# Attention in a macaron layer: the key and value projections trade quarters, and VectorE adds the output into x

## The edit

The value and key projections trade places: keys of u + 2 are projected in the second quarter (i = 1, behind the first product with the values), values of u + 2 in the last one (behind the fourth score tile and the third product). The rounding of keys by ScalarE and their low part by VectorE move to the third quarter, and VectorE's addition of the value bias behind the fourth low part. The scaling on ScalarE, the tile `outp`, the semaphore `scaled` and GpSimd's addition are gone: VectorE multiplies each output tile of 256 columns in its bank by the inverse row sum and adds it into x. VectorE's fourth maximum stands ahead of its fourth low part, as before. The diff below is cut to the core: the loops over units stand with one quarter to a line and without the guards on the first and last units, and those of before by the names that the functions have after (`probs` is the low part of the turned probabilities, `sums` the reciprocal of the row sums).

```diff
-        outp = [m.sb(f"outp{o}", [P, 2, D]) for o in range(2)]
...
         def _(pool):
...
-            def add(u, o):
-                pool.wait_ge(q["scaled"], 2 * u + o + 1)
...
-                pool.tensor_tensor(c["x"][:, i:i + 2, :], c["x"][:, i:i + 2, :], outp[o][:], ALU.add
-                                   ).then_inc(q["x_added"], 1)
-            pool.wait_ge(q["bo_added"], 1)
             for n in range(U):
                 values(n)
-                if n >= 4:
-                    add(n - 4, 1)
-                if n >= 3:
-                    add(n - 3, 0)
...
         def _(pe):
...
             def output(u, o):
                 if 2 * u + o > 0:
-                    pe.wait_ge(q["scaled"], 2 * u + o)
+                    pe.wait_ge(q["x_added"], 2 * u + o)
...
             for u in range(U):
-                for i in range(4):
-                    turn_probs(u, i); scores(u + 1, i)
-                    if i > 0: probs_values(u, i - 1)
-                    if i == 0: output(u - 2, 1); queries(u + 2)
-                    if i == 2: output(u - 1, 0); values(u + 2)
-                    if i == 3: keys(u + 2)
-                probs_values(u, 3)
+                turn_probs(u, 0); scores(u + 1, 0); output(u - 2, 1); queries(u + 2)
+                turn_probs(u, 1); scores(u + 1, 1); probs_values(u, 0); keys(u + 2)
+                turn_probs(u, 2); scores(u + 1, 2); probs_values(u, 1); output(u - 1, 0)
+                turn_probs(u, 3); scores(u + 1, 3); probs_values(u, 2); values(u + 2)
+                probs_values(u, 3)
...
         def _(act):
             for u in range(U):
-                outputs(u - 1)
-                turned_probs(u, 0); values(u + 1); exps(u + 1, 0); scale(u - 2, 1)
-                turned_probs(u, 1); queries(u + 2); exps(u + 1, 1)
-                turned_probs(u, 2); exps(u + 1, 2); scale(u - 1, 0)
-                turned_probs(u, 3); exps(u + 1, 3); keys(u + 2)
+                outputs(u - 1)
+                turned_probs(u, 0); values(u + 1); exps(u + 1, 0)
+                turned_probs(u, 1); queries(u + 2); exps(u + 1, 1)
+                turned_probs(u, 2); keys(u + 2); exps(u + 1, 2)
+                turned_probs(u, 3); exps(u + 1, 3)
...
         def _(dve):
+            def add(u, o):
+                dve.wait_ge(q["out_done"], 2 * u + o + 1)
+                for t in range(2):
+                    i = 2 * o + t
+                    xs = c["x"][:, batch_of(u) * 4 + i, :]
+                    ins = dve.scalar_tensor_tensor(out=xs, in0=b_out[:, t * D:(t + 1) * D],
+                                                   scalar=rinv[:, u % 4, i:i + 1], in1=xs, op0=ALU.mult, op1=ALU.add)
+                ins.then_inc(q["x_added"], 1)
+            def sums(u):
+                if u >= 4:
+                    dve.wait_ge(q["x_added"], 2 * (u - 3))
+                dve.reciprocal(rinv[:, u % 4, :], rsum[:, u % 2, :]).then_inc(q["rinv_ready"], 1)
+                if u == 0:
+                    dve.wait_ge(q["bo_added"], 1)
             for u in range(U):
-                outputs(u - 1)
-                probs(u, 0); maxima(u + 1, 0); sums(u)
-                probs(u, 1); maxima(u + 1, 1); queries(u + 2)
-                probs(u, 2); maxima(u + 1, 2)
-                maxima(u + 1, 3); probs(u, 3); values(u + 2); keys(u + 2)
+                outputs(u - 1)
+                probs(u, 0); maxima(u + 1, 0); sums(u)
+                probs(u, 1); maxima(u + 1, 1); queries(u + 2); add(u - 2, 1)
+                probs(u, 2); maxima(u + 1, 2); keys(u + 2); add(u - 1, 0)
+                maxima(u + 1, 3); probs(u, 3); values(u + 2)
```

More of the change, by code:

```diff
@@ L1082, in attention @@
         sems = ("w_mul w_hi w_ready bo_added s_done nmax_ready exp_done rinv_ready t_done pt_hi pt_lo pv_done "
-                "q_done q_hi q_lo k_done k_hi k_lo v_done v_sum v_hi v_lo o_done o_hi o_lo out_done scaled x_added raw_in")
+                "q_done q_hi q_lo k_done k_hi k_lo v_done v_sum v_hi v_lo o_done o_hi o_lo out_done x_added raw_in")
         q = {n: m.sem(n) for n in sems.split()}
@@ L1162, in _ @@
                                ALU.add).then_inc(q["bo_added"], 1)
-            def add(u, o):
-                pool.wait_ge(q["scaled"], 2 * u + o + 1)
-                if 2 * u + o > 0:
-                    pool.wait_ge(q["x_added"], 2 * u + o)
-                i = batch_of(u) * 4 + 2 * o
-                pool.tensor_tensor(c["x"][:, i:i + 2, :], c["x"][:, i:i + 2, :], outp[o][:], ALU.add
-                                   ).then_inc(q["x_added"], 1)
-            pool.wait_ge(q["bo_added"], 1)
             for n in range(U):
                 values(n)
-                if n >= 4:
-                    add(n - 4, 1)
-                if n >= 3:
-                    add(n - 3, 0)
                 if n % (2 * B) in (3, 4) and pair_of(n) + 1 < PAIRS:
                     weights(pair_of(n) + 1, n % (2 * B) - 3)
[L1180 to L1183, removed]
         @block.tensor
@@ L1272, in _ @@
             for u in range(U):
-                for i in range(4):
[L1274 to L1288, removed]
+                turn_probs(u, 0)
+                if u + 1 < U:
+                    scores(u + 1, 0)
+                if u >= 2:
+                    output(u - 2, 1)
+                if u + 2 < U:
+                    queries(u + 2)
+                turn_probs(u, 1)
+                if u + 1 < U:
+                    scores(u + 1, 1)
+                probs_values(u, 0)
+                if u + 2 < U:
+                    keys(u + 2)
+                turn_probs(u, 2)
+                if u + 1 < U:
+                    scores(u + 1, 2)
+                probs_values(u, 1)
+                if u >= 1:
+                    output(u - 1, 0)
+                turn_probs(u, 3)
+                if u + 1 < U:
+                    scores(u + 1, 3)
+                probs_values(u, 2)
+                if u + 2 < U:
+                    values(u + 2)
                 probs_values(u, 3)
@@ L1336, in outputs @@
                 act.activation(oT[u % 2][0][:], b_o[:], ACT.Copy).then_inc(q["o_hi"], 1)
[L1338 to L1347, removed]
             norm_scalar(act, nb, ns, xT)
@@ L1359, in _ @@
                     outputs(u - 1)
[L1360 to L1373, removed]
+                turned_probs(u, 0)
+                if u + 1 < U:
+                    values(u + 1)
+                    exps(u + 1, 0)
+                turned_probs(u, 1)
+                if u + 2 < U:
+                    queries(u + 2)
+                if u + 1 < U:
+                    exps(u + 1, 1)
+                turned_probs(u, 2)
+                if u + 2 < U:
+                    keys(u + 2)
+                if u + 1 < U:
+                    exps(u + 1, 2)
+                turned_probs(u, 3)
+                if u + 1 < U:
+                    exps(u + 1, 3)
             outputs(U - 1)
-            scale(U - 2, 1)
-            for o in range(2):
-                scale(U - 1, o)
         @block.vector
@@ L1408, in maxima, with probs, queries, keys @@
                                   accum_out=nmax[:, u % 2, i:i + 1]).then_inc(q["nmax_ready"], 1)
+            def add(u, o):
[6 more added lines that the diff above has]
+                ins.then_inc(q["x_added"], 1)
             def outputs(u):
                 low(oT[u % 2][0][:], b_o[:], oT[u % 2][1][:], "o_hi", u + 1, "o_lo")
+            def probs(u, i):
+                low(prT[i % 2][0][:], b_t[i % 2][:], prT[i % 2][1][:], "pt_hi", 4 * u + i + 1, "pt_lo")
+            def sums(u):
[4 more added lines that the diff above has]
+                    dve.wait_ge(q["bo_added"], 1)
+            def queries(u):
+                low_biased(qT, b_p[0], "q", "bq", u)
+            def keys(u):
+                low_biased(kT, b_p[1], "k", "bk", u)
             norm_vector(dve, c, nb, ns, xT, False)
             for u in range(2):
-                low_biased(qT, b_p[0], "q", "bq", u)
-                low_biased(kT, b_p[1], "k", "bk", u)
+                queries(u)
+                keys(u)
                 values(u)
@@ L1422, in _ @@
                     outputs(u - 1)
[L1423 to L1439, removed]
+                probs(u, 0)
+                if u + 1 < U:
+                    maxima(u + 1, 0)
+                sums(u)
+                probs(u, 1)
+                if u + 1 < U:
+                    maxima(u + 1, 1)
+                if u + 2 < U:
+                    queries(u + 2)
+                if u >= 2:
+                    add(u - 2, 1)
+                probs(u, 2)
+                if u + 1 < U:
+                    maxima(u + 1, 2)
+                if u + 2 < U:
+                    keys(u + 2)
+                if u >= 1:
+                    add(u - 1, 0)
+                if u + 1 < U:
+                    maxima(u + 1, 3)
+                probs(u, 3)
+                if u + 2 < U:
+                    values(u + 2)
             outputs(U - 1)
+            add(U - 2, 1)
+            for o in range(2):
```

(1 more changed line is left out.)

## What the kernel has to compute

```python
def _L0_attn_ref(x, wq_codes, wq_scales, bq, ...):
    q = _mxfp4_matmul(x, wq_codes, wq_scales) + bq
    k = _mxfp4_matmul(x, wk_codes, wk_scales) + bk
    v = _mxfp4_matmul(x, wv_codes, wv_scales) + bv
    ...
    scores = jnp.einsum('bqhd,bkhd->bhqk', q, k) / jnp.sqrt(jnp.float32(HEAD_DIM))
    attn = jax.nn.softmax(scores, axis=-1)
    out = jnp.einsum('bhqk,bkhd->bqhd', attn, v).reshape(B, S, NUM_HEADS * HEAD_DIM)
    return _mxfp4_matmul(out, wo_codes, wo_scales) + bo

x = x + 0.5 * _L0_ffn_ref(_layernorm(x, axis=-1), ...)
x = x + _L0_attn_ref(_layernorm(x, axis=-1), ...)
x = x + 0.5 * _L0_ffn_ref(_layernorm(x, axis=-1), ...)
```

## The kernel as it stood

| | us |
|---|---|
| median of 3 runs | 1411.84 |
| lowest, highest | 1409.57, 1415.27 |
| the profiled execution: its own time | 1406.95 |
| the profiled execution: its span | 1405.2 |
| TensorE matmul busy | 1185.2 (84%) |
| TensorE weight load busy | 993.1 (71%) |
| VectorE busy | 757.9 (54%) |
| ScalarE busy | 717.6 (51%) |
| GpSimd busy | 517.2 (37%) |

### One profiled run, no edit

How to read it: one execution, slowest core, us unless ns; L and a number is a source line. 1 busy time by engine, 2 the same in 40 slices (tenths; PEclk the granted TensorE clock), 3 DMA queues, 4 the chain that set the end, 5 groups by cost and what they waited for, 6 DMA issues and landing times. The chain is left out here.

```text
span 1405.2 us, 20594 instructions
## 1 busy us (share of the span) xinstructions
PE 1185.2 (84%) x7111; PEld 993.1 (71%) x7113; DVE 757.9 (54%) x1753; ACT 717.6 (51%) x1584; POOL 517.2 (37%) x398
## 2 busy tenths in 40 slices
PE   3687893289999999999999999999999995687883
PEld 2576763168888888888788788888788874566652
DVE  3335557645555555555555555555565553235656
ACT  2222340146666666666666666666666663222440
POOL 2114356344424334433424432532623233114456
PEclk7778896589999999999999999999999997779996
DMA  6801665211101100100200200200100004701855
GB/s 247 298 1 34 198 197 187 64 34 31 35 1 28 36 3 20 42 4 6 56 4 1 60 5 1 60 5 0 31 1 1 1 1 176 258 1 34 249 196 197
DMA packets 96197, 98.56 MB, mean 70 GB/s; under 512 B 42096, under 2 KB 85856, under 8 KB 96096
## 3 DMA queue, kind: packets, MB, share of 16 engines
q1 hardware_dynamic: 88896, 71.05, 16.6%
q10 hardware_dynamic: 4128, 16.78, 2.9%
q0 software_dynamic: 3072, 9.44, 2.0%
HBM read 68.94 MB, written 28.31 MB: 69 GB/s over the span
## 5 line engine op out<-in xcount | busy, mean ns | idle before, releaser
L1384 DVE TENSOR_TENSOR at_prT<-at_b_t,at_prT 128x512 fp32r<-128x512 f32 x256 | 176.3, 689 | 246.1 <-ACT at_prT L1330 240.3
L1323 ACT ACTIVATE at_pr<-at_b_s,at_nmax 128x512 f32<-128x512 f32 x256 | 176.6, 690 | 208.6 <-DVE at_junk L1407 140.6
L1154 POOL TENSOR_TENSOR at_v<-at_vs,at_v 128x512 fp32r<-128x512 f32 x64 | 82.8, 1294 | 504.0 <-ACT at_v L1315 503.9
L1407 DVE TENSOR_SCALAR_CACHE_REDUCE at_junk<-at_b_s 128x512 bf16<-128x512 f32 x256 | 174.7, 683 | 79.9 <-PE at_b_s L1191 79.9
L1168 POOL TENSOR_TENSOR keep_x<-keep_x,at_outp 128x512 f32<-128x512 f32 x128 | 165.3, 1292 | 22.6 <-ACT at_outp L1346 13.6
L1237 PE MATMUL at_b_t<-keep_ident,at_pr 128*128 128x128 f32 x1024 | 153.4, 272 | 1.6 <-ACT at_pr L1323 1.6
L1330 ACT ACTIVATE at_prT<-at_b_t 128x512 fp32r<-128x512 f32 x256 | 152.7, 597 | 2.1 <-PE at_b_t L1237 2.1
L1189 PE MATMUL at_b_s<-at_kT,at_qT 128*128 128x512 f32 x256 | 121.2, 474 | 30.8 <-issue 29.9
L1237 PEld LDWEIGHTS at_b_t<-keep_ident,at_pr 128*128 128x128 f32 x1024 | 125.3, 141 | 27.1 <-ACT at_pr L1323 2.0
L1346 ACT ACTIVATE at_outp<-at_b_out,at_rinv 128x256 f32<-128x256 f32 x256 | 107.0, 471 | 57.4 <-POOL keep_x L1168 54.1
L1189 PE MATMUL at_b_p<-at_xT,at_w 128*128 128x512 f32 x256 | 101.6, 397 | 9.6 <-POOL at_w L1148 8.8
(11 more groups left out here) (192 smaller groups left out, 2927.3 us busy)
## 6 DMA issues: line engine op xcount, KB each, us to landing
zrows<-keep_zero ACTq DMA_DIRECT2D x2, 8192.0 KB, 27.1
f_raw<-zrows SPq DMA_DIRECT2D x32, 512.0 KB, 5.3
f_raw<-in_gate_w SPq DMA_DIRECT2D x32, 256.0 KB
f_raw<-in_up_w SPq DMA_DIRECT2D x32, 256.0 KB
f_raw<-in_down_w SPq DMA_DIRECT2D x64, 128.0 KB
rows<-f_xn SPq DMA_DIRECT2D x8, 512.0 KB, 5.2
keep_x<-in_x SPq DMA_DIRECT2D x1, 2048.0 KB, 12.2
at_raw_c<-in_wq_codes SPq DMA_DIRECT2D x8, 256.0 KB
```

Source lines behind the costliest of these rows:

```text
L1154: pool.tensor_tensor(lo, vs[half][:].rearrange("p t f -> p (t f)"), f32(hi), ALU.subtract).then_inc(q["v_lo"], 1)
L1323: act.activation(pr[u % 2][:, i, :], b_s[i % 2][:], ACT.Exp, bias=nmax[:, u % 2, i:i + 1], scale=SCALE, accum_out=rsum[:, u % 2, i:i + 1]) ...
L1384: dve.tensor_tensor(dst, bank, f32(hi), ALU.subtract).then_inc(q[done], 1)
L1407: dve.tensor_scalar(junk[i % 2][:], b_s[i % 2][:], -SCALE, None, ALU.mult, ALU.min, accum_out=nmax[:, u % 2, i:i + 1]).then_inc(q["nmax_re ...
```

## On the chip

New time over old: 0.9629, so faster.

| | before | after |
|---|---|---|
| median, us | 1409.35 (10 runs) | 1359.41 (9 runs) |
| lowest to highest, us | 1407.81 to 1415.27 | 1351.67 to 1360.01 |
| profiled execution: time, span | 1406.95, 1405.2 | 1357.85, 1356.1 |
| VectorE, ScalarE, GpSimd busy, us | 757.9, 717.6, 517.2 | 853.0, 625.5, 354.4 |

The medians lie 49.9 us apart, the two profiled executions 49.1. The ratio goes with the means of the runs (1410.2 and 1357.9 us) and is 0.9629 (95% interval 0.9612 to 0.9647): 52 us, or 3.7%, less. The ten runs of before are those ahead of the prediction and those beside the changed kernel.

The account below looks back on a forecast made before the run. TensorE was taken as the attention stage's bound, with one regular hole waiting for the keys. From 1411.8 us, 43 for the hole and 1 for a shorter tail came off, 3 for waits went on: 1371 us, range 1362 to 1391.

Parts of the forecast that it names:

- 3 us for waits behind the additions: Last quarter of a unit, VectorE: addition ahead of fourth maximum and fourth low part; 3 us taken back for waits.
- 1 us back at the end: End of the attention: a shorter tail, entered as a gain of 1 us.
- The hole and its size: TensorE's regular wait for the keys' low part before a unit's first score matmul; earlier keys win about 43 us.
- The addition as a price: VectorE gets four operations of 0.45 us each, 1.8 us a unit; load from about 7.8 to 9.6 us, which fits.
- the prediction had 0.2: Last quarter, VectorE: the fourth low part lands only some 0.2 us before its matmuls want it.
- The way to slower: VectorE additions of 0.75 us delay the fourth low part 0.9 us every unit: 1425 us; slower given 0.04.

## Review

### Why the prediction was right in direction and 12 us too high

**The main cause.** Before, the attention's next scores started 1.09 us behind the first of their transposes, now 0.35, because they need the keys' low part and the key projection came last; a unit took 13.64 us, now 12.93. Close behind this wait stood a second one: ScalarE's scaling waits for GpSimd's additions, and the rounding of the turned probabilities stands behind the scaling in ScalarE's order. With the new order of the projections alone, this circle of waits holds a unit at 13.42 us. The change takes both away, the first by the new place of the keys, the second by doing scaling and addition on VectorE. By the ratios the kernel gains only 12 us with the new order alone (0.9914), 10 us with the addition on VectorE alone, placed where it holds nothing up (0.9930), and 52 us with both (0.9629). With the new order and, in place of the addition on VectorE, no more than two further tiles between ScalarE and GpSimd, TensorE also waits for nothing and a unit takes 12.93 us (0.9667): what the addition on VectorE gives to a unit is the missing wait for GpSimd, not less work on ScalarE.

**The step that failed.** The prediction gave the new place of the keys 43 us and entered the addition on VectorE as a price: 1411.8 - 43 + 3 - 1 = 1371 us, with 3 us for waits behind the additions and 1 us back at the end. That had the wrong sign, and it left out the second wait. The keys' new place alone gains 12 us, not 43. The additions made TensorE wait for nothing, and beside ending the second wait, taking the scaling and the addition off ScalarE and GpSimd gave 3.2 + 3.7 = 6.9 us where 1 us was entered. That is 8.9 of the 11.6 us by which the sum was too high; 0.2 us more is the hole, and 2.5 us is that the median of before came out at 1409.35 us, where three runs had given 1411.84.

**The hole and its size: right, in part by luck.** The prediction took 43 us from the idle weight load ahead of the scores; 61 units gave 43.2 us. The step from "the hole is there" to "moving the keys closes it" came out for this change and was incomplete as a reason: it asked when the keys would be ready, and not what the next latest event in a unit was. Moving the key projection alone (13.42 us a unit), or pulling it forward by one product in the old order (13.48 us), closes the hole or nearly does, and opens another in front of a product with the values. That the 43 us came all the same is luck as far as the prediction goes: the same change also removed the second wait, of which it did not know.

**The addition as a price: nothing to pay.** After the change TensorE shows no wait at all between 310 and 1090 us. The additions were estimated at 0.45 us each and measure 0.474, but two in a row advance VectorE by only 0.78 us (708.77 to 709.55). The low part of the fourth quarter of a unit is ready 0.57 us ahead of its product, where the prediction had 0.2.

**What was left out.** The 6.9 us are 3.2 us of irregular waits in four units where GpSimd prepared weights and its addition came late (entered as nothing), and 3.7 us at the end, where scaling and GpSimd's addition stood one behind the other (entered as 1 us). With the addition on VectorE alone, no unit is longer than 13.67 us, and the end takes 26.27 us instead of 29.56 (25.89 with the whole change). From the joint median of before, 1409.35 - 46.4 - 3.7 = 1359.3 us, against 1359.41 measured; this leaves out the two stretches that are not explained, 1.5 us less ahead of the attention and 2.5 us more behind it.

**The way to slower: real as a mechanism, not met here.** The prediction's way to slower had additions that hold up the low part of the fourth quarter. Doing each addition twice does just that, by 0.59 us a unit, and the kernel takes 1398.97 us. With the addition in the old order of projections, behind the queries on VectorE, it is the output matmuls that wait, a unit takes 14.23 us and the kernel 1438.72 us, slower than before. So the new order also makes room for the addition: the key projection now stands between the two output halves that TensorE computes in a unit.

The Trainium skill, Perfetto Trace Analysis, section Optimization Strategy, says that a gap that repeats on the engine that should be saturated can mean that there isn't room enough for the next tile to be allocated. The kernel with the new order agrees for the second wait: with four tiles for the scaled outputs instead of two, a unit went from 13.42 to 12.93 us. For the first, 0.71 us, order and not room was the cause. The same page, section Identifying the Most-Contended Engine, says that matmul busy time is no good measure of how close TensorE is to its limit, and names the matmul arithmetic done against its peak, and the weight-load busy time, instead. This case agrees for the weight loads, in 400 to 1000 us of the two kernels, before and after (sum, then busy time of matmul, weight load, VectorE, ScalarE, GpSimd, granted clock):

```profile
400.00:1000.00 600.00, 577.28 (x3333) 492.95 (x3332) 346.92 (x748) 393.62 (x877) 230.24 (x164) 1.00 0.07 21
```

```profile
400.00:1000.00 600.00, 600.00 (x3530) 521.71 (x3530) 434.21 (x973) 350.27 (x742) 130.38 (x83) 1.00 0.07 21
```

Matmul busy time rises by 3.9% and now reads 100%, weight-load busy time by 5.8%; units per time rise by 13.64 / 12.93 = 5.5%. The granted clock is 1.00 in both, the higher of TensorE's two levels (2.4 GHz), so no part of this stretch's gain comes from the clock.

### What to carry to other kernels

When one regular wait sets the period, look for the next longest circle before counting the gain: follow each engine's order from the last product of a unit round to the next, other engines' waits included, and take the difference to that circle. A buffer that two engines share can put a wait in front of unrelated work that stands behind it in an engine's order; a second pair of tiles may give nearly the same as moving the work (1362.59 against 1359.41 us here). Where work moves to another engine, its place in that engine's order decides as much as its length: the same addition gave 1400 or 1439 us.

### What the runs showed of the hardware that was not expected

After the change, two additions of 128x256 from PSUM on VectorE, each 0.474 us long in the groups, start 0.39 us apart, so a pair shows 0.87 us but holds the engine for 0.78 (708.77 to 709.55). The first of the three score matmuls of 128x512 behind transposes shows 475 ns and is followed after 0.31 us, the others about 393 ns and 0.23 us, also after the change, where nothing waits (they start at 708.52, 708.84 and 709.07, and the next product at 709.30).
